# Causal attention: transposes as row tiles in pairs of chunks, and two row groups clipped on ScalarE

**Profile.** One profiled execution on the slowest core, in us unless ns is written; L12 is line 12 of the kernel. 1 busy time (PEld: TensorE's weight loads), 2 busy tenths in 40 slices (PEclk: granted clock), 3 DMA queues, 4 the chain that ended last, 5 costly groups with the idle time before them and its releaser, 6 DMA issues. The chain is left out here.

```text
span 3846.4 us, 91300 instructions
## 1 busy us (share of the span) xinstructions
PE 3742.8 (97%) x36049; PEld 2621.6 (68%) x36049; DVE 2786.6 (72%) x5593; ACT 1637.7 (43%) x3138; POOL 843.2 (22%) x1486
## 2 busy tenths in 40 slices
PE   7999999999999999989999999999999999999999
PEld 3555555555555555568887788888888888788887
DVE  4444444444444444189999999999999999999996
ACT  3222222222222222046555555555555556555554
POOL 1333333333333333311111111111111111111110
PEclk9999999999999999989999999999999999999999
DMA  3111110111101110232222222223222223222221
GB/s 103 33 33 33 33 33 27 33 33 33 33 27 33 33 33 21 56 107 66 66 67 63 63 60 79 78 75 97 59 72 78 72 74 93 59 73 79 78 75 39
DMA packets 111180, 221.30 MB, mean 58 GB/s; under 512 B 8160, under 2 KB 85472, under 8 KB 102624
## 3 DMA queue, kind: packets, MB, share of 16 engines
q1 hardware_dynamic: 110816, 216.19, 19.2%
HBM read 165.70 MB, written 50.47 MB: 56 GB/s over the span
## 5 line engine op out<-in xcount | busy, mean ns | idle before, releaser
L802 ACT ACTIVATE probs<-ps_attn 128x512 f32<-128x512 f32 x2176 | 1183.8, 599 | 891.0 <-PE ps_attn L941 880.6
L941 PE MATMUL ps_attn<-ident,rows 128*128 128x128 f32 x8704 | 1165.1, 275 | 0.5
L941 PEld LDWEIGHTS ps_attn<-ident,rows 128*128 128x128 f32 x8704 | 986.6, 141 | 174.1 <-issue 59.4
L872 DVE TENSOR_SCALAR rows<-rows,row_max 128x1664 f32<-128x1664 f32 (+15 forms) x1024 | 801.4, 783 | 0.0
L795 POOL TENSOR_SCALAR_AFFINE_SELECT rows<-rows 128x128 f32<-128x128 f32 x1024 | 299.9, 293 | 1838.0 <-DVE rows L872 1838.0
L441 DVE TENSOR_TENSOR act<-ps,silu_w 128x512 f32<-128x512 f32 x256 | 175.2, 689 | 641.8 <-POOL silu_w L238 641.8
L953 PE MATMUL ps_attn<-probs,vx 128*32 128x128 f32 x17408 | 596.0, 274 | 0.0
L238 POOL TENSOR_TENSOR silu_w<-silu,weightT 128x512 f32<-128x512 f32 x256 | 338.5, 1322 | 1068.0 <-ACT silu L312 1067.2
L953 PEld LDWEIGHTS ps_attn<-probs,vx 128*32 128x32 f32 x17408 | 467.4, 110 | 116.6 <-issue 70.0
L863 DVE CUSTOM_DVE_ANT_0 rows<-ps_attn,early 128x1024 f32<-128x1024 f32 (+7 forms) x512 | 504.7, 986 | 29.9 <-PE ps_attn L927 24.1
L863 DVE CUSTOM_DVE_ANT_0 rows<-ps_attn,factor 128x1024 f32<-128x1024 f32 (+7 forms) x512 | 504.4, 985 | 17.4 <-PE ps_attn L927 12.0
(11 more groups left out here) (105 smaller groups left out, 2981.0 us busy)
## 6 DMA issues: line engine op xcount, KB each, us to landing
early<-table SPq DMA_DIRECT2D x32, 1024.0 KB, 19.2
factor<-table SPq DMA_DIRECT2D x32, 1024.0 KB, 19.2
q_parts<-early SPq DMA_DIRECT2D x96, 128.0 KB
k_parts<-early SPq DMA_DIRECT2D x96, 128.0 KB
early<-q_parts SPq DMA_DIRECT2D x32, 384.0 KB
early<-k_parts SPq DMA_DIRECT2D x64, 192.0 KB
qx<-q_parts SPq DMA_DIRECT2D x32, 384.0 KB
kx<-k_parts SPq DMA_DIRECT2D x64, 192.0 KB
```

What stands on the lines that cost most here:

```text
L802: nc.scalar.activation(dst, src, func, scale=scale).then_inc(t_read, 1)
L872: nc.vector.tensor_scalar(row, row, 0.0, top[:, s % NTOP:s % NTOP + 1], ALU.max, ALU.subtract).then_inc(row_done, 1)
L941: last = nc.tensor.transpose(bank_of("chunk", c)[:, at:at + P], rows[q][:, r, k * P:(k + 1) * P], ident[:])
```

**Starting point.**

| What | Before |
|---|---|
| time, median of three runs | 3846.93 us (3846.81 to 3847.51) |
| the profiled execution: time, span | 3848.17 us, 3846.4 us |
| TensorE matmul busy | 3742.8 us (97%) |
| TensorE weight load busy | 2621.6 us (68%) |
| VectorE busy | 2786.6 us (72%) |
| ScalarE busy | 1637.7 us (43%) |
| GpSimd busy | 843.2 us (22%) |
| mean granted TensorE clock | 0.996 of full speed |

**Computes.**

```python
xn = layernorm(x)                                   # x: (4, 2048, 256) f32
# attention: 16 heads of 16 columns
q, k, val = heads(xn @ Wq), heads(xn @ Wk), heads(xn @ Wv)
R = abs(pos[:, None] - pos[None, :])
R_hat = (1 + exp(v)) / (1 + exp(v - w * R))         # per head
scores = relu(q @ k.T) * R_hat
scores = where(causal, -inf, scores)
attn = softmax(scores / sqrt(16))
ctx = (attn @ val).reshape(b, n, 256)
attention = ctx @ Wo + bo
# a gated FFN with two of eight experts' low-rank updates, on the same xn
out = x + attention + ffn(xn)
```

**Modification.** Transposes are made for a pair of chunks at a time. Each block's 128 query rows are split in two halves of 64 partitions, which are two row tiles of TensorE; the upper halves of both chunks go to one bank and the lower halves to another. ScalarE reads the two banks as before, 512 columns at a time. A phase on TensorE is now one pair's transposes, then two outputs with the scores ahead of each; every score matmul is made in column tiles of 32, as the outputs are. The accumulator is copied out right after the exponentials of its pair. For the groups q = 0 and 1 ScalarE clips the rows (Relu) and subtracts the maximum (Identity with a negated maximum as bias), in two passes at fixed places among the pairs; VectorE keeps these for q = 2 and 3.

```diff
-NPROB = 12
+NPAIR = 6
+HALF = P // 2
-        probs = [sb(f"probs{i}", [P, CHUNK]) for i in range(NPROB)]
+        less_top = sb("less_top", [P, 2, QUAD])
+        probs = [sb(f"probs{i}", [P, 2, CHUNK]) for i in range(NPAIR)]
...
+        ACT_QUADS = (0, 1)
+        by_act = [n for n, (u, q, r) in enumerate(tiles) if q in ACT_QUADS]
...
+        for n in by_act:
+            u, q, r = tiles[n]
+            c = first_chunk[u] + (1, 13)[q] + 2 * r
+            relu_after[c] = n
+            less_after[c + 2] = n
...
-        BATCH, LAG_P, LAG_E, LAG_F = 8, 2, 1, 4
-        LEAD, T_SHARE = 84, 0.625
+        BATCH, LAG_P, LAG_E, LAG_F = 2, 2, 0, 4
+        LEAD = 92
...
-                evac_after.setdefault(min(c + LAG_E, NC - 1), []).append((u, half))
+                evac_after.setdefault(min((c + LAG_E) | 1, NC - 1), []).append((u, half))
...
-            slots_after[c] = next_slots(c, QUAD * (T_SHARE * (c + 1) + (1 - T_SHARE) * outputs))
             for k in batch_after.get(c, ()):
+                slots_between[k] = next_slots(c, QUAD * outputs)
                 outputs += 1
-                if k % 2 and k != batch_after[c][-1]:
-                    slots_between[k] = next_slots(c, QUAD * (T_SHARE * (c + 1) + (1 - T_SHARE) * outputs))
...
+            def relu(n):
+                u, q, r = tiles[n]
+                row = rows[q][:, r, 0:(QUAD * q + r + 1) * P]
+                act_e.wait_ge(scaled, slot_of[n] + 1)
+                nc.scalar.activation(row, row, ACT.Relu).then_inc(relu_done, 1)
+
+            def less_max(n):
...
+                nc.scalar.activation(row, row, ACT.Identity, bias=less_top[:, i // QUAD % 2, r:r + 1]).then_inc(clipped, 1)
...
-            for c in range(NC):
-                exponent(c)
+            for c in range(1, NC, 2):
+                for h in range(2):
+                    exponent(c // 2, h)
                 if c == NC - 1:
                     break
                 for u, half in evac_after.get(c, ()):
                     accumulated(u, half)
+                if c in less_after:
+                    less_max(less_after[c])
+                if c in relu_after:
+                    n = relu_after[c]
+                    if tiles[n][2] == 0:
+                        negate(n)
+                    relu(n)
...
-                for q, r, k in blocks:
-                    at = strip(q, r) * P
-                    last = nc.tensor.transpose(bank_of("chunk", c)[:, at:at + P], rows[q][:, r, k * P:(k + 1) * P], ident[:])
-                last.then_inc(t_psum, 1)
...
+                for h in range(2):
+                    wait_for_bank(pe, "half", (j, h))
+                last = {}
+                for c in (2 * j, 2 * j + 1):
+                    u, half, blocks = chunks[c]
+                    for q, r, k in blocks:
+                        at = (QUAD * (c % 2) + strip(q, r)) * HALF
+                        for h, own in enumerate((slice(0, HALF), slice(HALF, P))):
+                            last[h] = nc.tensor.transpose(bank_of("half", (j, h))[:, at:at + HALF], rows[q][own, r, k * P:(k + 1) * P], ident[own, own])
...
             for c in range(NC):
-                transposed(c)
-                for s in slots_after[c]:
-                    scores(s)
+                if c % 2:
+                    transposed(c // 2)
                 for k in batch_after.get(c, ()):
+                    for s in slots_between[k]:
+                        scores(s)
                     output(k)
-                    for s in slots_between.get(k, ()):
-                        scores(s, strips=QUAD)
```

More of the change, by code:

```diff
@@ L591, in attention @@
         top = sb("row_max", [P, NTOP])
-        unused = sb("unused", [P, NTOP])
-        probs = [sb(f"probs{i}", [P, CHUNK]) for i in range(NPROB)]
+        less_top = sb("less_top", [P, 2, QUAD])
+        probs = [sb(f"probs{i}", [P, 2, CHUNK]) for i in range(NPAIR)]
         o_parts = [sb(f"o_parts{i}", [P, NQ, P]) for i in range(2)]
@@ L613, in attention @@
         t_psum, t_read = sem("t_psum"), sem("t_read")
+        negated, relu_done, clipped = sem("negated"), sem("relu_done"), sem("clipped")
         pv_done, o_done = sem("pv_done"), sem("o_done")
@@ L641, in attention @@
         ends_tile = lambda s: s + 1 == NS or slots[s + 1][0] != slots[s][0]
+        ACT_QUADS = (0, 1)
+        by_act = [n for n, (u, q, r) in enumerate(tiles) if q in ACT_QUADS]
+        clipped_at = {n: i + 1 for i, n in enumerate(by_act)}
+        row_done_at = {n: i + 1 for i, n in enumerate(n for n in range(len(tiles)) if n not in clipped_at)}
+        slot_of = {n: s for s, (n, k0, kn) in enumerate(slots)}
+        relu_after, less_after = {}, {}
+        for n in by_act:
[3 more added lines that the diff above has]
+            less_after[c + 2] = n
         key_blocks = [0]
@@ L657, in attention @@
         output_at = {k: c for c, ks in batch_after.items() for k in ks}
+        boundary = lambda c: min(x for x in batch_after if x >= min(c, NC - 1))
         evac_after, fold_after, ctx_after, proj_after = {}, {}, {}, {}
@@ L661, in attention @@
                 c = output_at[last_of_half[u, half]]
-                evac_after.setdefault(min(c + LAG_E, NC - 1), []).append((u, half))
-            fold_after.setdefault(min(c + LAG_F, NC - 1), []).append(u)
+                evac_after.setdefault(min((c + LAG_E) | 1, NC - 1), []).append((u, half))
+            fold_after.setdefault(boundary(c + LAG_F), []).append(u)
         evacs_before = {c: sum(output_at[last_of_half[u, half]] < c for u in range(NU) for half in range(2)) for c in batch_after}
@@ L668, in attention @@
                 for d in range(DT):
-                    ctx_after.setdefault(min(c + 3 + 8 * d, NC - 1), []).append((b, g, d))
+                    ctx_after.setdefault(boundary(c + 3 + 8 * d), []).append((b, g, d))
                 for half in range(2):
-                    proj_after.setdefault(min(c + 19 + 8 * half, NC - 1), []).append((b, g, half))
+                    proj_after.setdefault(boundary(c + 19 + 8 * half), []).append((b, g, half))
         made, made_at = 0, {}
@@ L679, in next_slots @@
             return range(first, made)
-        slots_first, slots_after, slots_between = next_slots(-1, 0), {}, {}
+        slots_first, slots_between = next_slots(-1, 0), {}
         outputs = 0
         for c in range(NC):
-            slots_after[c] = next_slots(c, QUAD * (T_SHARE * (c + 1) + (1 - T_SHARE) * outputs))
             for k in batch_after.get(c, ()):
+                slots_between[k] = next_slots(c, QUAD * outputs)
                 outputs += 1
-                if k % 2 and k != batch_after[c][-1]:
-                    slots_between[k] = next_slots(c, QUAD * (T_SHARE * (c + 1) + (1 - T_SHARE) * outputs))
             made_at[c] = made
@@ L699, in attention @@
         for c in range(NC):
-            ring.append(("chunk", c))
+            if c % 2:
+                ring += [("half", (c // 2, h)) for h in range(2)]
             if c < NC - 1:
@@ L793, in _ @@
                 diag = rows[q][:, r, t * P:(t + 1) * P]
-                pool.wait_ge(row_done, n + 1)
+                if n in clipped_at:
+                    pool.wait_ge(clipped, clipped_at[n])
+                else:
+                    pool.wait_ge(row_done, row_done_at[n])
                 nc.gpsimd.affine_select(out=diag, in_=diag, compare_op=ALU.is_ge, fill=MASKED, base=0,
@@ L802, in read, with exponent, negate @@
                 nc.scalar.activation(dst, src, func, scale=scale).then_inc(t_read, 1)
[L804 to L807, removed]
+            def exponent(j, h):
+                if j >= NPAIR:
+                    act_e.wait_ge(pv_done, 2 * (j - NPAIR) + 2)
+                read("half", (j, h), probs[j % NPAIR][:, h, :], bank_of("half", (j, h)), ACT.Exp, SM_SCALE)
+            def negate(n):
+                s = slot_of[n]
+                act_e.wait_ge(scaled, s + QUAD)
+                nc.scalar.activation(less_top[:, (clipped_at[n] - 1) // QUAD % 2, :], top[:, s % NTOP:s % NTOP + QUAD], ACT.Copy, scale=-1.0).then_inc(negated, 1)
+            def relu(n):
[4 more added lines that the diff above has]
+            def less_max(n):
+                u, q, r = tiles[n]
+                i = clipped_at[n] - 1
+                row = rows[q][:, r, 0:(QUAD * q + r + 1) * P]
+                act_e.wait_ge(negated, i // QUAD + 1)
+                act_e.wait_ge(relu_done, i + 1)
+                nc.scalar.activation(row, row, ACT.Identity, bias=less_top[:, i // QUAD % 2, r:r + 1]).then_inc(clipped, 1)
             def accumulated(u, half):
@@ L855, in scale @@
                 if row_free(s) > freed[s]:
-                    dve.wait_ge(t_psum, ring_at["chunk", row_free(s)] + 1)
+                    dve.wait_ge(t_psum, ring_at["half", (row_free(s) // 2, 1)] + 1)
                 if k0:
@@ L869, in less_max @@
                 u, q, r = tiles[n]
+                if n in clipped_at:
+                    return
                 row = rows[q][:, r, 0:k0 + kn]
```

(39 more changed lines are left out.)

**Estimate beforehand.** TensorE and VectorE, both full, set 33.5 us a unit; afterwards about 30 us for any engine plus some 1.5 of coupling made 31.7. Saving 1.8 x 64 = 115 us gave 3732 us, range 3630 to 3890.

**After the run.** The kernel now needs 5.0% more time.

The changed kernel takes 4039.55 us (median of four, 4036.99 to 4044.70) against 3847.15 us: a ratio of 1.0502 (95% interval 1.0484 to 1.052), 192.4 us slower, or 3.0 us more for each of the 64 units. The profiled execution has a span of 4039.4 us. So no engine is as full as TensorE and VectorE were, and the kernel is slower.

A forecast was written before the change was run, and what follows sets the result against it.

The forecast's parts named there:

- VectorE's relief: Attention stage: VectorE loses eight clip-and-subtract passes a unit, 4.1 us, so 32.6 becomes 28.5 us a unit.
- TensorE's waits for VectorE: Attention stage: TensorE was to wait less for VectorE; the slower case put this at 1.5 us a unit.
- ScalarE's load: Attention stage: two passes a row, 269 to 1039 ns each, add 10.5 us a unit; 19.6 becomes 30.1 us.
- coupling through three banks adds some 1.5: Attention stage: surcharge of some 1.5 us a unit on the about 30 us that any engine needs, giving 31.7.
- the bunching of ScalarE's passes in five pairs of chunks: Attention stage: ScalarE's q = 1 rows fall in five pairs of chunks; noted without a size of its own.
- no engine needs more than about 30 us: Attention stage: after the change every engine's work fits in about 30 us a unit, before the coupling surcharge.
- Row tiles: Transposes on TensorE: two 64-row tiles at once cut a chunk from some 430 to 220-300 ns, 4 to 7 us a unit.
- The rival that the prediction named: Transposes: 64-row weight loads don't overlap, gaps stay; 3.5 us a unit more, 4070 us; chance of slower 0.24.
- The gaps: TensorE's tile-shape changes: about 13 more round trips a unit, two gaps of 0.20 us each, 5 us a unit.
- the 0 to 2 us that the prediction gave it: TensorE in the attention stage: net gain a unit from cheaper transposes against added gaps, 0 to 2 us.

**Why the prediction was wrong.**

The prediction was 3732 us, 115 us faster, with a range of 3630 to 3890; the kernel took 4039.55 us, 192 us slower.

**The main cause.** ScalarE's row passes stand in its in-order queue ahead of the exponentials that free TensorE's banks, and TensorE stands still meanwhile. Cutting these passes to 8 columns, with the rest of the change in place, took 171.8 us off, of the 192 lost; putting the clip back on VectorE took 132 off; and the move alone in the old kernel made it 278 us slower.

**VectorE's relief: near in size, wrong in worth.** Forecast 4.1 us less a unit; the busy time of its clip passes fell from 801.4 to 549.3 us, 3.9 us for each of 64 units, that of the whole engine by 167.3 us, 2.6 us a unit. But TensorE's waits for VectorE, which were to shrink, grew: ahead of the weight loads of the scores from 95.0 us (before, 1700 to 3800 us) to 163.0 (after, 1700 to 3990 us). At the end of a unit the scores of the shortest rows now come two by two while VectorE is at its longest rows. With at most one slot of scores released ahead of an output the kernel took 3978.3 us, 61 us less, but these waits still came to 166 us, in more and shorter pieces. So the clump is not their only cause, and the other stays open.

**ScalarE's load: near, by two errors that cancel.** Forecast 10.5 us more a unit; its busy time rose by 593.1 us, 9.3 us a unit. The passes are longer than extrapolated (300 to 1111 ns for the clip and 403 to 1221 ns for the subtraction, forecast 269 to 1039; 777.6 us in all, 12.2 us a unit), but neighbours overlap. The subtraction reads its bias from a column, and the trace has 103 ns more for it than for the clip at 128 columns and 110 ns at 1024. The Trainium skill (ScalarE: Activation LUTs, What ACT_TABLE_LOAD costs) puts a pointer operand at about 93 ns; the trace is close to that.

**The step that failed: "coupling through three banks adds some 1.5" us.** The sum took the fullest engine's load per unit and added this surcharge. The prediction had itself named the bunching of ScalarE's passes in five pairs of chunks, and gave it no term of its own. Measured over the attention stage, TensorE's matmuls were idle for 339.7 of 2290 us, 5.4 us for each of 62.6 units (17,024 half transposes, 272 a unit; before, 0.9 us a unit): 222.4 us of it ahead of transposes until an exponential had read its bank, 104.4 us ahead of scores until VectorE had read theirs. In a pair with two passes, ScalarE needs two exponentials (1.1 us) and up to 1.1 + 1.1 us of rows; these pairs took 2.4 to 3.1 us where others take 1.65. A pair needs two of the three banks, so the debt of such a pair isn't carried over to the pairs in which ScalarE is idle. The length of the passes cost 171.8 / 64 = 2.7 us a unit.

A second term of the sum was low: "no engine needs more than about 30 us". The prediction itself left TensorE at 32.6 us (2041.1 us for 62.6 units) less 0 to 2, so 30.6 to 32.6; it was busy for 31.2 us a unit. With the passes cut to 8 columns and at most one slot of scores released ahead of an output, the kernel still took 3834 us, about where the old order stands: TensorE was busy for 30.9 us a unit there, and idle for 2.6.

**Row tiles: right in kind, smaller in size.** Sixteen half transposes take 0.71 us where eight whole ones took 1.04 to 1.09: 355 ns a chunk, forecast 220 to 300. Undoing them in the kernel with short passes cost 203 us, 3.2 us a unit, forecast 4 to 7. The Trainium skill (TensorEngine Tiling (Array Packing), Tiling Modes) states that different tiles load weights and multiply in parallel; the trace agrees: sixteen weight loads of 141 ns on average take 0.58 to 0.61 us together. The rival that the prediction named, transposes that don't get cheaper and 4070 us, comes near the measured time by another mechanism.

**The gaps: one in a round trip, not two.** The prediction took two gaps of 0.20 us for each change of tile shape; its rows show one. In the changed kernel a gap of 0.20 us stands ahead of a pair's transposes, but none behind row-tile transposes, where the scores' weight loads follow at once (the transposes' end at 2501.49 us, the next start at 2501.55). With whole transposes there are two, 0.20 us ahead and 0.17 us behind. Making the transposes and outputs for one pair of chunks at a time nevertheless ate what the row tiles give: with whole transposes and short passes the kernel took 4070.6 us, 223 us or 3.5 us a unit more than before, with a lighter VectorE. Of this 3.1 us a unit is busy time of the outputs, which took 765.4 us for 16,824 in twos and 579.7 us for 16,912 in batches of eight chunks. Together TensorE's load fell from 32.8 us a unit (2041.1 us for 62.3 units, counted by its transposes) to 31.2, within the 0 to 2 us that the prediction gave it. With the clip on VectorE, which was 94.5% busy there, pairs and row tiles brought no gain: the kernel took 3907.6 us.

**What to carry to other kernels.**

A busy share over a stage says little about an in-order engine that two others meet at: compare its load with theirs in each phase, as long as the buffers between them reach. Work that is moved to an idle engine must fit into the gaps of what that engine is already holding up, in pieces no longer than the slack of the banks, or it can cost more than it frees (278 us here, moved alone; of the lengths only the full one and 8 columns were run). And a cheaper step pays where its engine sets the pace: the row tiles were worth 203 us in a kernel of this study in which TensorE was 97% busy without them. With the clip back on VectorE, which was then 94.5% busy, the kernel with row tiles was 60 us slower than the one before, though what they were worth in it was not tested.

**What was not expected of the hardware.**

After two waits for VectorE of 0.94 and 1.39 us at the end of a unit of the changed kernel, TensorE's granted clock was 0.56 of full speed for 3.9 us (2063.0 to 2066.9), close to the lower level of 1.2 GHz: it had been busy for 2.25 of the 4.10 us ahead, and the same sixteen transposes took 1.12 us and not 0.71. After the same waits one unit later (to 2099.4 us) they took 0.71 us, so it doesn't follow every time. Over the attention stage the kernel before had a granted clock of 1.00, the one after 0.98, the one with the clip on VectorE 0.97.

In the kernel with ScalarE's passes cut to 8 columns and at most one slot of scores ahead of an output, TensorE stood for 2.65 us ahead of an output at 2082.6 us with nothing that the profile shows to wait for; waits of over 1 us of that kind are absent in the attention stage of the kernel before, where the longest was 0.4 us. The changed kernel has 122,554 instructions and 6.18 MB on the instruction queue, the one before 91,300 and 4.24 MB.

The traces tie these waits to the loading of the program. In the kernel with the short passes alone 28 weight loads of the attention stage stood for more than 1 us with nothing that the profile shows to wait for, 64.3 us together; in the one just named 31 (73.8 us); in the one with the clip on VectorE 28 (67.7 us). Each wait ended 2.3 to 2.9 us (one 3.5 us) after a transfer on the instruction queue had begun, while such transfers begin about every 6 us. The kernel before and the one with short passes and whole transposes (105,146 instructions) have no such wait. The changed kernel has two (5.5 us) with as many instructions as the short-pass kernels, so their number alone doesn't bring them; no run changed it by itself.
